# Keys ahead of queries, a buffer of its own for block 3, a copy on another engine, fillers at the rows, and two value projections at another place

## The chip, the cores and the metric

The kernel runs on the 8 cores of one Trainium2 chip, one program per core, each on its own image of the batch. The cores do not exchange data. The metric is the device time of the slowest core in microseconds; three runs of the kernel before gave a median of 819.76 us. A core has five engines with an instruction stream each: TensorE (PE, with its weight loads shown as PEld), VectorE (DVE), ScalarE (ACT), GpSimd (POOL) and SyncE (SP). Every stream runs in order, and the streams meet at semaphores.

## The reference

Four layers on an image x of 64 channels and 64 x 64 pixels (N = 4096). Layers 0, 1 and 3 are attentions over all pixels, layer 2 is a pair of binary 3 x 3 convolutions.

```python
# layer 0: quantised attention, 32 channels in q, k, v
q = conv1x1(xq, fq_weight(wq), bq); k = conv1x1(xq, fq_weight(wk), bk); v = conv1x1(xq, fq_weight(wv), bv)
z = softmax(q @ k, axis=-1) @ v;  out = fq_act(xq + conv1x1(fq_act(z, s_in), fq_weight(wp), bp), s_out)
# layer 1: attention whose scores are themselves exponentials of distances
similarity = exp(-dist_sq / (2 * sigma * sigma));  x = x + softmax(similarity) @ v
# layer 2: two sign convolutions with biases and prelu
# layer 3: attention with a softmax over the other axis, 8 channels in f and g
beta = softmax(f.T @ g, axis=1);  out = gamma * (h @ beta) + x
```

## The kernel before, in words

The 4096 pixels are cut into 4 blocks of 1024 queries (BLOCKS) and the keys into 32 chunks of 128 (CHUNKS). An attention layer is a loop of 4 x 32 steps; each step computes scores of one chunk against one block on PE, exponentials on ScalarE, and the weighing with the values on PE. The sums of the exponentials are shared by PE, VectorE, GpSimd and accumulating transfers that GpSimd issues (`sum_v<-probs`). The exponentials lie in a ring of six buffers (`probs`): a step's exponentials wait until the weighing and the sum of the step six before are done.

The order of all work is written out by hand. Time is counted in slots; a slot has no fixed length, it is only the order in which each engine's stream is written. `START[L]` is the slot of layer L's first step (START[0] = 12, and START[1], MIDDLE, START[3] follow from it). `TASKS[slot]` and `MAXIMA[slot]` hold what is done beside the steps. In a slot PE does its score, then the rows of a block's maxima (`ROWS_OF_MAXIMA`), then the slot's maxima, the weighing of two or more slots before, and last the tasks; ScalarE does a slot's tasks one slot later and VectorE two slots later.

*Start.* For each block j of layer 0, PE projects queries and keys (`project`, L951), ScalarE rounds them to 16 bits into `high` (`first_parts`, L797), VectorE takes the remainder into `low` (`second_parts`, L1376), and these parts are placed into `q[0]` and `k[0]`: block 0 by copies on ScalarE and VectorE, blocks 1 to 3 by 12 transfers each on SP's queue, four to `q` and four to `k` out of `high`, two and two out of `low` (L593 to L600), on one semaphore per block. `high` and `low` have two buffers, so block 3 waits in `first_parts` until block 1's twelve transfers have landed. Then come the 32 wide maxima of the first block of queries (`wide_maximum`, L1185): four groups of eight, one per block of keys; each is three matmuls in layer 0 (two in layer 3), a ScalarE pass (`find_excess`, L868) and a VectorE pass (L1291). The value projections (`transposed_values`, L980; ScalarE takes them, L787) of blocks 1 to 3 stand behind groups two, three and four. VectorE's own maxima (L1414) and GpSimd's parts (L685 to L669) follow, PE turns the parts to rows (L988), ScalarE copies them into `q[0]`, and the first score (L1079) can run. At layer 0's first rows PE runs eight filler matmuls (`warm`, L944), at layer 3's none.

*End of layer 1.* The last block's weighings (L1132) fill `ps_o`. VectorE copies it to `unnorm` (`take_weighted`, L617), takes the reciprocal of the sums (`invert`, L1508), PE spreads it (`spread_inverses`, L1176, after eight fillers for this block), and VectorE multiplies (`divide`, L1518). The convolutions of layer 2 follow.

*Start of layer 3.* Value projections of blocks 0 and 1 stand beside the wide maxima (slots m+16 and m+17 of `lay_out_middle`, m+17 holding group one); those of blocks 2 and 3 stand in the loop, at START[3] + 2 and + 5 (`lay_out_rest`). VectorE adds the rows into the keys (`shift_queries`, L1421).

Of the kernel before, what the change touches and what calls it, by code (L numbers as in the profile page):

```python
# [26 lines left out]
F16 = mybir.dt.float16  # L27
# [7 lines left out]
D = 32  # L35
P = 128
HALF = 512
# [116 lines left out]

START = {0: 12}
START[1] = START[0] + STEPS
# [50 lines left out]
def lay(slot, *task):  # L207
    TASKS[slot].append(task)


def lay_out_start():

    for j, (slot, bank, at) in enumerate(((2, SPARE, 3), (2, SUMS, 5), (3, SPARE, 6), (3, SUMS, 7))):
        if j >= 2:
            lay(slot, "warm", 12, 3)
        lay(slot, "qk", 0, j, bank)
        lay(at, "v", 0, j, None, MAX_BANK + j % 2)
    lay_out_wide_maxima(0, (4, 5, 6, 7))

# [21 lines left out]
def lay_out_maxima(L):  # L241

    for j in range(BLOCKS):
# [4 lines left out]
        if j:  # L248
            for n, lo, hi in maxima_by_slot(L, j):
                MAXIMA[start + n] += [(L, j, i) for i in range(lo, hi)]  # L250


def lay_out_rest(L):

    for slot, j in ((2, 2), (5, 3)):
        lay(START[L] + slot, "v", L, j, None, SPARE)

# [28 lines left out]
def lay_out_middle():  # L286
# [23 lines left out]
    lay(m + 16, "v", 3, 0, None, SPARE)  # L310
    lay(m + 17, "v", 3, 1, None, SUMS)
    lay_out_wide_maxima(3, (m + 17, m + 18, m + 19, m + 20))

# [5 lines left out]
lay_out_maxima(3)  # L319
lay_out_rest(3)  # L320

# [20 lines left out]
def program(nc, a_x, a_wall, a_fq, a_conv, a_convn, a_vec, a_cst, out):  # L342
    ctx = ExitStack()
    with ctx:
# [153 lines left out]
        tile_ready = sem("tile_ready")  # L498
        placed = {L: [sem(f"placed_{L}_{j}") for j in range(BLOCKS)] for L in (0, 1)}
        v_ready = sems("v_ready")  # L500
# [38 lines left out]

        def high_places(L, j):  # L540

            n = block_number(L, j) % 2
            return [(dst[row:row + D, pixels(j, t)], high[64 * t + D * i:64 * t + D * (i + 1), n, :])
                    for t in range(2) for i, dst, row in ((0, q[L], 0), (0, q[L], D), (1, k[L], 0), (1, k[L], 2 * D))]

        def low_places(L, j):

            n = block_number(L, j) % 2
            return [(dst[row:row + D, pixels(j, t)], low[64 * t + D * i:64 * t + D * (i + 1), n, :])
                    for t in range(2) for i, dst, row in ((0, q[L], 2 * D), (1, k[L], D))]  # L550

# [28 lines left out]
        def _(sp):  # L580
# [8 lines left out]
            sp.dma_start(conv_whole, a_convn).then_inc(conv_loaded, 16)  # L589
            for L in (0, 1):  # L590
                for j in range(BLOCKS):

                    if (L, j) in PLACED_BY_ENGINES:  # L593
                        continue
                    sp.wait_ge(high_ready[L], j + 1)
                    for dst, src in high_places(L, j):
                        sp.dma_start(dst, src).then_inc(placed[L][j], 16)
                    sp.wait_ge(low_ready[L], j + 1)
                    for dst, src in low_places(L, j):
                        sp.dma_start(dst, src).then_inc(placed[L][j], 16)  # L600
            for j in range(BLOCKS):
# [183 lines left out]
        def _(act):  # L785
# [3 lines left out]
            def first_parts(L, j, at):  # L789

                n = block_number(L, j)
                if n > 1:

                    before = block_before(L, j, 2)
                    act.wait_ge(placed[before[0]][before[1]], PLACED)
                act.wait_ge(proj_ready[L], j + 1)
                act.activation(high[:, n % 2, :], landing(at), ACT.Identity, bias=v(V_BQK[L])).then_inc(high_ready[L], 1)  # L797
                if (L, j) in PLACED_BY_ENGINES:
                    act.wait_ge(high_ready[L], j + 1)
                    for dst, src in high_places(L, j)[1::2]:  # L800
                        act_copy(dst, src).then_inc(placed[L][j], 16)

# [95 lines left out]
            for slot in range(SLOTS):  # L898
# [21 lines left out]
                if before and before[0] == 1 and before[1] % 2 == 0:  # L920
                    second_exp(before[1])
                for L in (0, 3):
                    take_weighted(act, act_copy, slot, L)
# [8 lines left out]
        def _(pe):  # L932
# [85 lines left out]
            def task(kind, *of):  # L1018
# [19 lines left out]
                elif kind == "wp":  # L1038
# [11 lines left out]
                    reader[at] = (end_ready, j + 1)  # L1050

            def score(L, g):
                j, c = g // CHUNKS, g % CHUNKS
                if L == 1:
                    into(2 * (g % 2), 2 * (g % 2) + 1)
                if c == 0:

                    pe.wait_ge(rows_taken[L], {0: 2, 1: 4, 3: 1}[L] * (j + 1))
                if g == 0 and L != 1:

                    pe.wait_ge(pool_ready, KEYS_STEP)
                if g < CHUNKS and c % QCHUNKS == 0:
                    if L == 3:
                        pe.wait_ge(tile_ready, 2 * (c // QCHUNKS) + 2)
                    else:
                        pe.wait_ge(placed[L][c // QCHUNKS], PLACED)
                    if L == 1 and c:

                        pe.wait_ge(rows_taken[1], 4 * (c // QCHUNKS + 1))
# [97 lines left out]
            def spread_inverses(L, j):  # L1167

                if L == 1 and j == BLOCKS - 1:
                    warm(8, 2)  # L1170
                into(SPARE)
# [13 lines left out]
            def wide_maximum(L, i):  # L1185
# [4 lines left out]
                if qc == 0:  # L1190
                    if L == 3:
                        pe.wait_ge(tile_ready, 2 * keys + 2)
                    else:
                        pe.wait_ge(placed[L][keys], PLACED)
                if i == 0:
# [16 lines left out]
            def maximum(L, j, i):  # L1212
                if j == 0:
                    wide_maximum(L, i)
                    return

                qc, kg = maximum_of(L, i)
                at = max_bank(L, i)
# [23 lines left out]
            for slot in range(SLOTS):  # L1242
# [3 lines left out]
                if slot in ROWS_OF_MAXIMA:  # L1246
                    L, j = ROWS_OF_MAXIMA[slot]
                    into(*(SPARE,) if L == 0 else (MAX_BANK, MAX_BANK + 1))
                    if L == 0 and j == 0:
                        warm(8, SUMS)  # L1250
# [27 lines left out]
        def _(dve):  # L1278
# [88 lines left out]
            def second_parts(L, j, at):  # L1367

                n = block_number(L, j)
                if L == 1 and j in ON_VECTOR:  # L1370
                    before = block_before(L, j, 2)
                    dve.wait_ge(placed[before[0]][before[1]], PLACED)
                    dve.wait_ge(proj_ready[L], j + 1)
                    ts(high[:, n % 2, :], landing(at), v(V_BQK[L]), None, ALU.add).then_inc(high_ready[L], 1)
                dve.wait_ge(high_ready[L], j + 1)
                stt(low[:, n % 2, :], landing(at), v(V_BQK[L]), high[:, n % 2, :], ALU.add, ALU.subtract).then_inc(low_ready[L], 1)  # L1376
                if (L, j) in PLACED_BY_ENGINES:
                    for dst, src in high_places(L, j)[0::2]:
                        dve.tensor_copy(dst, src).then_inc(placed[L][j], 16)
                    dve.wait_ge(low_ready[L], j + 1)  # L1380
                    for dst, src in low_places(L, j):
                        dve.tensor_copy(dst, src).then_inc(placed[L][j], 16)
                    dve.wait_ge(placed[L][j], PLACED)
                    ts(negated[0:PARTS, :], q[0][0:PARTS, 0:BLOCK], -1.0, None, ALU.mult).then_inc(negated_ready[0], 1)
# [172 lines left out]
            for slot in range(SLOTS):  # L1557
# [9 lines left out]
                for L in LAYERS:  # L1567
                    before = attention_step(slot, VECTOR_LAG[L])
                    if before and before[0] == L:
                        vector_part_of_sums(*before)  # L1570
                take_weighted(dve, dve.tensor_copy, slot, 1)
                if slot in inversions:
# [117 lines left out]
```

## Time and profile before

| | us |
|---|---|
| median of three runs | 819.76 |
| the profiled execution | 818.13 |
| its span, first to last instruction, slowest core | 816.2 |
| PE busy | 758.0 |
| GpSimd busy | 610.2 |
| ScalarE busy | 596.8 |
| VectorE busy | 504.7 |

A busy time counts an engine's instructions, without its waits. Matmuls are pipelined and the ends of their records are modelled. In a timeline, the name after the line is the operation, then output <- inputs, and in square brackets how long the engine had been idle before and what ended that idle time. The granted clock (PEclk) is TensorE's, 1.00 being 2.4 GHz and 0.50 being 1.2 GHz.

### The profile page before, as it was taken

What the parts mean: (1) busy time and instruction counts of PE and PEld (TensorE: products, weight loads), DVE (VectorE), ACT (ScalarE), POOL (GpSimd) and SP (SyncE); (2) the same over time, 40 slices, a digit from 0 to 9 for tenths busy, and PEclk for the clock granted to TensorE, in tenths of its full rate; (3) what the DMA queues carried; (4) which work ended last, traced back from release to release, by engine and by line L of the source; (5) the groups of instructions that cost most, each with busy time, mean ns of one, the idle gap of its engine ahead of it and who ended that gap; (6) DMA issues with size and microseconds to landing.
All of it is one profiled execution on the core that took longest, in us unless ns stands there. A gap on an engine that the chain in (4) does not pass through costs nothing.

```text
span 816.2 us, 13133 instructions; the slowest of 8 cores (813.0 to 816.2 us)
## 1 busy us (share of the span) xinstructions
PE 758.0 (93%) x4931; PEld 223.1 (27%) x4931; DVE 504.7 (62%) x742; ACT 596.8 (73%) x849; POOL 610.2 (75%) x420
## 2 busy tenths in 40 slices
PE   5889999999989889999999999988899989989997
PEld 2243333333333313221122221253232222222222
DVE  7779878877736665059340030188969879788362
ACT  1566665675687699999999999546857657657683
POOL 8708889779769776879889899642069788788595
PEclk9999999999999999999999999999979999999999
DMA  5104835836810000000000000000008638358242
GB/s 140 38 23 107 163 76 129 173 73 133 166 32 8 14 1 21 1 1 0 1 1 1 0 1 1 1 1 1 1 26 167 117 101 157 67 135 161 53 84 46
DMA packets 17632, 49.46 MB, mean 61 GB/s; under 512 B 3104, under 2 KB 5792, under 8 KB 17568
## 3 DMA queue, kind: packets, MB, share of 16 engines
q0 software_dynamic: 11520, 41.95, 24.9%
q1 hardware_dynamic: 6048, 6.67, 3.0%
q8 instruction: 39, 0.64, 0.3%
q14 instruction: 25, 0.20, 0.1%
HBM read 2.86 MB, written 1.05 MB: 5 GB/s over the span
## 4 chain that ended last, share of the span: by engine, by line
PE 58%; issue 12%; DVE 11%; ACT 9%; POOL 8%; DMA 1%; SPq 0%; ACTq 0%; DVEq 0%; POOLq 0%
PE ps_o L1132 20%; PE ps_s L1079 11%; PE ps_o L1108 9%; PE ps_m L1225 6%; POOL sum_p L708 6%; ACT probs L892 4%; PE ps_s L1225 3%; PE ps_d L1145 3%; ACT sim L912 2%; DVE sim L1291 2%; ACT probs L917 1%; DVE padded L557 1%; DVE maxes L1296 1%; PE ps_d L980 1%; PE ps_d L1176 1%
## 5 line engine op out<-in xcount | busy, mean ns | idle before, releaser
L708 POOL TENSOR_TENSOR sum_p<-sum_p,probs 128x1024 f32<-128x1024 f32 x171 | 428.3, 2505 | 36.8 <-ACT probs L917 17.7
L917 ACT ACTIVATE probs<-ps_s 128x512 f32<-128x512 f32 x512 | 276.9, 596 | 134.5 <-PE ps_s L1079 127.3
L1132 PE MATMUL ps_o<-probs,values 128*64 128x512 f32 x1024 | 279.1, 624 | 13.9 <-ACT probs L892 9.6
L1296 DVE TENSOR_REDUCE maxes<-ps_m 128x1 f32<-128x512 f32 x252 | 167.4, 685 | 30.9 <-PE ps_m L1225 27.5
L1079 PE MATMUL ps_s<-q,k 128*128 128x512 f16 x512 | 155.5, 384 | 4.5 <-ACT probs L917 2.9
L912 ACT ACTIVATE sim<-ps_s 128x1024 f32<-128x1024 f32 x128 | 130.1, 1094 | 7.3 <-PE ps_s L1079 7.2
L892 ACT ACTIVATE probs<-sim 128x2048 f32<-128x2048 f32 x64 | 126.8, 1982 | 2.0 <-POOL sum_p L708 1.9
L1296 DVE TENSOR_REDUCE maxes<-ps_s 128x1 f32<-128x512 f32 x132 | 90.7, 687 | 24.9 <-PE ps_s L1225 15.9
L1225 PE MATMUL ps_m<-k,q 96*128 96x512 f16 (+1 forms) x252 | 86.9, 394 | 3.3 <-DVE maxes L1296 2.8
L1108 PE MATMUL ps_o<-probs,values 128*32 128x256 f32 x1024 | 82.3, 393 | 0.3 <-ACT unnorm L787 0.3
L617 DVE COPY unnorm<-ps_o 128x512 f32<-128x512 f32 x4 | 2.8, 692 | 127.6 <-PE ps_d L1145 83.5
L1132 PEld LDWEIGHTS ps_o<-probs,values 128*64 128x64 f32 x1024 | 51.4, 135 | 101.2 <-issue 56.7
L728 POOL DMA_DIRECT2D sum_v<-probs x67 | 64.6, 972 | 16.1 <-ACT probs L917 12.9
L1079 PEld LDWEIGHTS ps_s<-q,k 128*128 128x128 f16 x512 | 36.9, 97 | 119.6 <-issue 44.0
L1548 DVE TENSOR_TENSOR sum_v<-sum_v,probs 128x1024 f32<-128x1024 f32 x26 | 51.1, 1964 | 24.5 <-ACT probs L917 15.8
L708 POOL TENSOR_TENSOR sum_p<-probs 128x1024 f32<-128x1024 f32 x12 | 29.3, 2445 | 49.3 <-ACT probs L917 34.2
L1079 PE MATMUL ps_s<-k,q 32*128 32x512 f16 x256 | 52.0, 395 | 1.2 <-ACT probs L917 1.2
L1225 PE MATMUL ps_s<-k,q 96*128 96x512 f16 (+1 forms) x132 | 51.6, 391 | 0.8 <-DVE maxes L1296 0.6
L1225 PEld LDWEIGHTS ps_m<-k,q 96*128 96x128 f16 (+1 forms) x252 | 20.9, 94 | 75.5 <-DVE maxes L1296 66.3
L685 POOL TENSOR_SCALAR own<-own 128x8 f32<-128x8 f32 x8 | 3.7, 466 | 48.2 <-DVE own L1414 48.2
L1108 PEld LDWEIGHTS ps_o<-probs,values 128*32 128x32 f32 x1024 | 20.3, 108 | 52.4 <-issue 38.7
L1291 DVE CUSTOM_DVE_ANT_0 sim<-ps_s,sim 128x512 f32<-128x512 f32 x44 | 29.0, 688 | 8.9 <-ACT sim L868 8.3
(222 smaller groups left out, 732.0 us busy)
## 6 DMA issues: line engine op xcount, KB each, us to landing
sum_v<-probs POOLq DMA_DIRECT2D x80, 512.0 KB, 4.6
xin<-in_x SPq DMA_DIRECT2D x4, 256.0 KB, 7.6
out<-x SPq DMA_DIRECT2D x4, 256.0 KB, 3.4
q<-high SPq DMA_DIRECT2D x28, 32.0 KB, 1.9
k<-high SPq DMA_DIRECT2D x28, 32.0 KB, 1.9
x<-in_convn SPq DMA_DIRECT2D x1, 576.0 KB, 8.6
q<-low SPq DMA_DIRECT2D x14, 32.0 KB, 2.1
k<-low SPq DMA_DIRECT2D x14, 32.0 KB, 2.4
```

Source lines behind the costliest of these rows:

```text
L708: tt(total[:, :], other, probs_of(L, g), ALU.add).then_inc(pool_sum[L], 1)
L728: pool.dma_start(total, probs_of(L, g), accum_op=ALU.add).then_inc(queue_sum[L][chain], 16)
L892: act.activation(probs[:, to:to + 2, :], sim[:, at:at + 2, :], ACT.Exp).then_inc(probs_ready[1], 1)
L912: act.activation(sim[:, g % 4, :], s_tile(g), ACT.Exp).then_inc(sim_ready, 1)
L917: act.activation(probs_of(L, g)[:, bank(t)], landing(score_bank(L, g, t)), ACT.Exp)\
L1079: mm = pe.matmul(ps_s[:, at, :], keys, queries, start=True, stop=True)
L1108: mm = pe.matmul(ps_o[D * a:D * (a + 1), col:col + width], left, right[:, a * width:(a + 1) * width], start=(c == 0 and n == 0), stop=(las ...
L1132: mm = pe.matmul(ps_o[half(t), :], values[L][:, c, :], probs_of(L, g)[:, bank(t)], start=(c == 0), stop=(c == CHUNKS - 1))
L1225: pe.matmul(landing(at), left, right, start=True, stop=True).then_inc(max_ready[L], 1)
L1291: dve.tensor_tensor_reduce(excess(i), landing(pair_banks(i)[0]), excess(i), 1.0, LEAST, ALU.add, ALU.max, maxes[:, at:at + 1]).then_inc(ma ...
L1296: dve.tensor_reduce(maxes[:, at:at + 1], landing(max_bank(L, i)), AX.X, ALU.max).then_inc(max_taken[L], 1)
L1548: tt(total, other, probs_of(L, g), ALU.add).then_inc(vector_sum[L], 1)
```

## The change

- START[0] is 13, and layer 0's wide maxima stand in slots 5 to 8 instead of 4 to 7. The projections keep their slots. So VectorE does the `low` parts of blocks 2 and 3 ahead of group one, and the value projections of blocks 1, 2 and 3 stand behind groups one, two and three.
- In layer 0 SP's queue places the keys of blocks 1 to 3 first and their queries after that, with a semaphore per block for each (`keys_placed`, `queries_placed`). Wide maxima and scores wait for keys; the maxima and scores of a block of queries wait for its queries.
- Block 3 of layer 0 has its `high` and `low` in a part of `x1` that is free until later, and waits for no transfer.
- The copy of layer 1's last block to `unnorm` is on ScalarE instead of VectorE, and the eight fillers in `spread_inverses` are gone.
- At the first rows of layer 3, too, eight fillers run.
- The value projections of blocks 2 and 3 of layer 3 move from START[3] + 2 and + 5 to m + 18 and m + 19.

```diff
-START = {0: 12}
+START = {0: 13}
...
-    lay_out_wide_maxima(0, (4, 5, 6, 7))
+    lay_out_wide_maxima(0, (5, 6, 7, 8))
...
-def lay_out_rest(L):
-
-    for slot, j in ((2, 2), (5, 3)):
-        lay(START[L] + slot, "v", L, j, None, SPARE)
...
     lay(m + 17, "v", 3, 1, None, SUMS)
+    lay(m + 18, "v", 3, 2, None, SPARE)
+    lay(m + 19, "v", 3, 3, None, SUMS)
...
+        def high_of(L, j):
+
+            if L == 0 and j == BLOCKS - 1:
+                return x1[:, bank(j)].bitcast(F16)[:, 0:HALF]
+            return high[:, block_number(L, j) % 2, :]
...
+        def wait_for_buffer(eng, L, j):
+
+            if L == 0:
+                if j == 2:
+                    eng.wait_ge(keys_placed[0], PLACED)
+                return
+            if j >= 2:
+                eng.wait_ge(placed[j - 2], PLACED)
+            else:
+                eng.wait_ge(keys_placed[2 - j], PLACED // 2)
+                eng.wait_ge(queries_placed[2 - j], PLACED // 2)
...
+            for kind, landed in ((1, keys_placed), (0, queries_placed)):
+                for j in range(1, BLOCKS):
+                    sp.wait_ge(high_ready[0], j + 1)
+                    for dst, src in high_places(0, j, (kind,)):
+                        sp.dma_start(dst, src).then_inc(landed[j], 16)
+                    sp.wait_ge(low_ready[0], j + 1)
+                    for dst, src in low_places(0, j, (kind,)):
+                        sp.dma_start(dst, src).then_inc(landed[j], 16)
...
             def first_parts(L, j, at):
 
-                n = block_number(L, j)
-                if n > 1:
-
-                    before = block_before(L, j, 2)
-                    act.wait_ge(placed[before[0]][before[1]], PLACED)
+                wait_for_buffer(act, L, j)
                 act.wait_ge(proj_ready[L], j + 1)
...
-                for L in (0, 3):
+                for L in (0, 3) if slot < START[1] + (BLOCKS - 1) * CHUNKS + WEIGH_LAG[1] else LAYERS:
                     take_weighted(act, act_copy, slot, L)
...
+            def wait_for_keys(L, j):
+
+                if L == 1:
+                    pe.wait_ge(placed[j], PLACED)
+                else:
+                    pe.wait_ge(keys_placed[j], PLACED // 2 if j else PLACED)
...
+                if L == 0 and j and c == 0:
+                    pe.wait_ge(queries_placed[j], PLACED // 2)
...
             def spread_inverses(L, j):
 
-                if L == 1 and j == BLOCKS - 1:
-                    warm(8, 2)
                 into(SPARE)
...
+                if L == 0 and i == 0:
+                    pe.wait_ge(queries_placed[j], PLACED // 2)
                 qc, kg = maximum_of(L, i)
...
-                    if L == 0 and j == 0:
+                    if j == 0:
                         warm(8, SUMS)
...
-                take_weighted(dve, dve.tensor_copy, slot, 1)
+                if slot < START[1] + (BLOCKS - 1) * CHUNKS + WEIGH_LAG[1]:
+                    take_weighted(dve, dve.tensor_copy, slot, 1)
```

## Rows read from the trace of the kernel before

**Rows 1.** The page, part 1: busy us (share of the span) xinstructions.
```profile
PE 758.0 (93%) x4931; PEld 223.1 (27%) x4931; DVE 504.7 (62%) x742; ACT 596.8 (73%) x849; POOL 610.2 (75%) x420
```

**Rows 2.** Timeline, start: us, duration, engine line operation, out<-in, count [idle before <-releaser].
```profile
22.07 1.22 SPq L597 DMA_DIRECT2D q<-high  x2
...
28.14 1.07 PE L951 MATMUL ps_o<-xq,wall 64*64 64x512 f32 x4 [1.33 <-POOL xq L646]
...
31.24 0.69 ACT L797 ACTIVATE high<-ps_o,vec 128x512 f16<-128x512 f32 x1 [5.13 <-DMA k<-low]
...
32.56 0.69 DVE L1291 CUSTOM_DVE_ANT_0 sim<-ps_s,sim 128x512 f32<-128x512 f32 x1 [5.03 <-ACT sim L868]
...
37.48 0.75 DVE L1376 SCALAR_TENSOR_TENSOR low<-ps_d,vec,high 128x512 f16<-128x512 f32 x1
...
47.67 0.59 SPq L600 DMA_DIRECT2D k<-low  x1
```

**Rows 3.** Timeline, second half of the wide maxima of layer 0, VectorE and PE.
```profile
44.66 0.69 DVE L1291 CUSTOM_DVE_ANT_0 sim<-ps_s,sim 128x512 f32<-128x512 f32 x1 [0.88 <-ACT sim L868]
...
49.95 1.10 PE L980 MATMUL ps_m<-wall,xq 128*128 128x64 f32 x8 [1.31 <-DVE maxes L1291]
...
52.26 0.69 DVE L1291 CUSTOM_DVE_ANT_0 sim<-ps_s,sim 128x512 f32<-128x512 f32 x1 [2.37 <-ACT sim L868]
...
56.91 1.89 PE L944 MATMUL ps_o<-filler 128*128 128x512 f16 x8
...
57.53 0.19 DVE L1414 TENSOR_REDUCE own<-maxes 128x8 f32<-128x32 f32 x1
...
60.46 0.60 PE L1079 MATMUL ps_s<-q,k 128*128 128x512 f16 x2 [0.77 <-ACT q L787]
```

**Rows 4.** Timeline, end of layer 1.
```profile
524.03 1.94 PE L1132 MATMUL ps_o<-probs,values 128*64 128x512 f32 x8
...
526.12 0.69 DVE L617 COPY unnorm<-ps_o 128x512 f32<-128x512 f32 x1 [44.07 <-PE ps_o L1132]
...
529.73 0.69 DVE L1518 TENSOR_TENSOR zt<-unnorm,ps_d 128x512 f32<-128x512 f32 x1 [1.26 <-PE ps_d L1176]
```

**Rows 5.** Timeline, end of layer 3.
```profile
809.16 1.94 PE L1132 MATMUL ps_o<-probs,values 128*64 128x512 f32 x8
...
809.30 1.76 DVE L1508 RECIPROCAL inverses<-ps_d 128x256 f32<-128x256 f32 x1 [9.64 <-PE ps_d L1145]
...
812.31 0.69 DVE L1518 TENSOR_TENSOR zt<-unnorm,ps_d 128x512 f32<-128x512 f32 x1 [1.26 <-PE ps_d L1176]
```

**Rows 6.** Timeline, VectorE, between groups one and two of layer 3's wide maxima.
```profile
576.89 0.69 DVE L1291 CUSTOM_DVE_ANT_0 sim<-ps_m,sim 128x512 f32<-128x512 f32 x1 [0.77 <-ACT sim L868]
```

**Rows 7.** Busy per stretch: PE, PEld, DVE, ACT, POOL, then granted clock, DMA, GB/s.
```profile
550.00:555.00 5.00, 3.03 (x24) 1.45 (x24) 4.83 (x8) 2.88 (x4) 1.77 (x2) 1.00 0.00 0
...
592.00:594.00 2.00, 1.09 (x9) 0.48 (x9) 0.36 (x1) 0.00 (x0) 0.61 (x3) 0.51 0.00 0
...
602.00:603.00 1.00, 1.00 (x8) 0.60 (x9) 0.07 (x1) 0.06 (x1) 0.27 (x1) 0.86 0.00 0
```

**Rows 8.** Timeline, PE, start of layer 3's loop.
```profile
592.91 0.62 PE L988 MATMUL ps_m<-ident,own_parts 128*32 128x128 f16 x8 [2.65 <-POOL own_parts L669]
...
598.09 1.97 PE L1132 MATMUL ps_o<-probs,values 128*64 128x512 f32 x4
...
608.17 1.08 PE L1132 MATMUL ps_o<-probs,values 128*64 128x512 f32 x4
...
609.71 1.08 PE L1132 MATMUL ps_o<-probs,values 128*64 128x512 f32 x4
```

**Rows 9.** DMA issues of 605 to 650: KB each, median us to landing.
```profile
sum_v<-probs POOLq DMA_DIRECT2D x12, 512.0 KB, 4.9
```

**Rows 10.** Timeline, GpSimd and ScalarE, first steps of layer 3.
```profile
604.17 4.79 POOL L708 TENSOR_TENSOR sum_p<-sum_p,probs 128x1024 f32<-128x1024 f32 x2 [1.89 <-ACT probs L917]
...
615.49 1.08 ACT L917 ACTIVATE probs<-ps_s 128x512 f32<-128x512 f32 x2 [0.25 <-PE ps_s L1079]
```

## What the change should do to the time

> **What bounds the kernel now.** I read the page first: TensorE (PE) is busy for 93% of the span [rows 1], so in the long loops time goes only where PE's stream gets shorter or its clock changes. The diff, though, touches three short stretches in which PE waits, so I read the timeline of each: the start, the end of layer 1, the start of layer 3. In each the question is which wait ends last. After each of them the work runs on in the same order, so that what is saved there moves everything behind it.
>
> At the start the chain runs over VectorE's 32 wide maxima (four groups of eight, one per block of keys). The first one starts at 32.56, because ScalarE's `high` of block 3 starts only at 31.24, after 5.13 us of waiting for a transfer of `k<-low`, although PE's projection of that block was over at 28.14 + 1.07 = 29.21 [rows 2]. At the end of layer 1 the chain is: last weighing, VectorE's copy, VectorE's reciprocal, PE's spread, the multiply [rows 4]. At layer 3's start PE waits 2.65 us for the row parts, and just then its granted clock falls to the lower level, 1.2 GHz (0.51 in 592 to 594, back at 0.86 in 602 to 603) [rows 7, 8].
>
> **Part 1, the start (keys first, own buffer, START 13).** *Removed:* ScalarE's wait before block 3's `high`. It can start at 29.26. VectorE now does both remaining `low` parts ahead of the first maximum: the second of them waits for `high`, which ends at about 29.95 (0.69), and takes 0.66 (the distance of 37.48 to the next at 38.14, one of two such rows) [rows 2]. The first maximum thus starts at about 30.62 in place of 32.56: 1.94 us gained. The same two `low` parts leave the gap between groups one and two: 2 x 0.66 = 1.32 gained.
>
> *Added:* the shift by a slot puts a value projection (PE L980, then ScalarE's copy) into each of the three gaps between groups; before, two gaps held one and the third came behind group four. The two known gaps cost VectorE 0.88 and 2.37 [rows 3]. The large one arises because PE waited for VectorE to drain the bank: the projection starts at 49.95, the next maximum at 52.26, 2.31 later. Which price the new gaps have depends on the bank that each projection takes. The first takes a bank that ScalarE frees, but the next pair of maxima wants the same bank, so it waits for the copy too: 0.88 + 0.4 = 1.3. The second waits for the last maximum but one: 2.37 less one maximum (0.6) = 1.8. The third waits for ScalarE, which runs about one maximum ahead: 1.6. Sum 4.7 against 3.25, 1.45 lost; bounds 3 x 0.88 = 2.6 and 3 x 2.37 = 7.1. Behind its new gap group two also runs at PE's pace, as groups three and four do (52.26 to 57.53 for eight, 0.65 each, against 37.48 - 32.56 for eight, 0.61 each): 0.3 lost. Net: 1.94 + 1.32 - 1.45 - 0.3 = **1.5 us**; with the bounds, from a loss of 0.9 to a gain of 3.6.
>
> *Order of transfers:* SP issues one in some 0.6 us [rows 2]; the 18 of the keys start at 22 as now, wait for the last `low` at 30.7, and end near 36. Blocks 1, 2 and 3 are wanted from about 37, 44 and 51 on, so keys-first alone is worth nothing here: before, block 1's keys had landed by 31.2 for use at 38.8. The 18 transfers of the queries end where the last ends now, near 47.7 + 0.6 [rows 2], and the next block's maxima begin at 57: hidden by 9 us. The rest of the start, own maxima at 57.53 to the first score at 60.46 [rows 3], stays 2.9 long. The eight fillers there (1.89, at 56.91) now start some 1.5 us ahead of their old place and end about 1 us before the rows; what that can cost is a rival below.
>
> **Part 2, the end of layer 1 (copy on ScalarE, no fillers in the spread).** PE's last weighings end at 524.03 + 1.94 = 525.97; the multiply starts at 529.73, 3.76 later, since the reciprocal stands behind VectorE's copy of 526.12 [rows 4]. Layer 3's end has already the form that layer 1 gets: the reciprocal (1.76) starts at 809.30 under the last weighings, which end at 809.16 + 1.94 = 811.10, and the multiply starts at 812.31, 1.21 later [rows 5]. Gain 3.76 - 1.21 = **2.5 us**. ScalarE's copy is hidden by PE's spread inside those 1.21; ScalarE has nothing else there. The eight fillers removed (1.9) had filled the wait for the reciprocal, which is gone. If the reciprocal were not covered, 0.6 (the copy alone) would be left.
>
> **Part 3, layer 3's start (values of blocks 2 and 3 moved, fillers at the rows).** *Moved values:* each now stands between two groups of wide maxima, as block 1's did, where VectorE idled 0.77 [rows 6]. Two more: 1.5 lost; nothing if hidden, 2 x 2.37 = 4.7 at worst [rows 3]. *Fillers:* eight at 0.22 (1.89 with the drain) [rows 3] run inside PE's wait of 2.65 [rows 8], so they delay nothing; without this cover they would cost 1.7. With them PE's remaining idle there is below 1 us. In 550 to 555 PE was busy for only 3.03 of 5 us and the granted clock stayed 1.00 [rows 7]; so I take it that the clock holds here.
>
> *What the higher clock gives:* from the first weighing (598.09) to the sixth (609.71) pass 11.62 us, with both value projections among them; at full clock one step takes 1.54 (608.17 to 609.71) [rows 8], five take 7.7: 3.9 gained, the two projections included. The rows ahead of it (0.62 [rows 8]) ran at half clock too, as did the first scores: halving the rows alone gives 0.3 more, halving two scores as well (0.60 a pair at full clock [rows 3]) some 0.7; I take 0.7. That makes 4.6 on PE. But the partial sums have to follow: GpSimd had 1.89 us idle before the adds at 604.17; without it and with an earlier first add its chain comes some 2.3 earlier [rows 10]. Its first queue copy follows those adds at 608.96, lands 4.9 later at 613.9 [rows 9], and ScalarE needs that buffer, chunk 5's, for chunk 11 at 615.49 [rows 10]: 1.6 to spare. The sums thus allow 2.3 + 1.6 = 3.9, less than PE's 4.6, so I take 3.9. Net 3.9 - 1.5 = **2.4 us**; bounds: 4.6 - 0 = 4.6 and 0 - 1.5 = -1.5 (the clock falls all the same, or the sums bind at once).
>
> **Sum.** 1.5 + 2.5 + 2.4 = 6.4 us. The profiled execution took 818.13 (span 816.2, 1.93 around it), so 811.7; the median of the runs is 819.76, 1.63 above it, so the forecast for the median is **813.4**.
>
> **Rivals.**
> (a) *Layer 3's gain is handed back to the sums.* GpSimd's chain with its queue is the bound of the block, and PE waits for buffers later. For it: only 1.6 us to spare. Against it: ScalarE's and PE's waits there name each other, none a transfer. Part 3 becomes -1.5 + about 1.5, that is 0: 819.76 - 4.0 = 815.8.
> (b) *Fillers that end before the rows hold no clock* (the other side). Place: PE's wait for the rows at both layer starts; in layer 0 they now end earlier than they did. If PE's clock falls to 1.2 GHz there too, layer 0 pays what layer 3 pays now, about 4.6, and layer 3's moved values cost about what they save in its loop, so part 3 is 0: 819.76 - 1.5 - 2.5 + 4.6 = 820.4, slower than before. It decides as soon as the windows behind both rows show 0.50. Against it: the gaps of 550 to 555 [rows 7].
> The Trainium skill (TensorE: Matmul & The Clock Gate, Part 1) says that throttled is the default state and that the activity monitor runs free of the kernel's start, so the same gap may cost the clock in one place and not in another; by that rule this rival keeps a chance although a gap of the same size did no harm elsewhere, and the trace bears out only the two levels.
> (c) *More than forecast.* The gaps of the start cost 0.88 each and the sums keep up: 3.6 + 2.5 + 4.6 = 10.7: 809.1.
> (d) *The start gives nothing* because the three projections drain VectorE at the full 2.37 each: -0.9 in place of 1.5: 819.76 - 4.0 = 815.8.
>
> **How the numbers follow.** The forecast (three gains near their size; alone 811 to 815.5) gets 0.58, (a) 0.13, (b) 0.08, (c) 0.11, (d) 0.10. The forecast, (a), (c) and (d) lie between 809 and 816; with the unknown bounds of parts 1 and 3 and the spread of the runs the range is 808.0 to 818.0, which leaves (b) out and the ends of (c). Two per cent, about what a measurement can tell from no change, is 16.4 us: faster needs 803.4 or less, beyond even (c) with everything hidden, 0.04; slower needs 836, 0.02; within 0.94.
>
> **What would show it.** Start: ScalarE's `high` of block 3 near 29.3 without a wait on a transfer; first maximum near 30.6; three VectorE gaps of 1.3, 1.8 and 1.6; own maxima near 56. Layer 1: multiply some 1.2 us after the last weighing. Layer 3: granted clock 1.00 in all windows behind the wide maxima, two more VectorE gaps near 0.8, and a first ScalarE wait for a queue sum about chunk 11. I am wrong if the clock falls behind layer 0's or layer 3's rows, if a value projection drains VectorE in more than one gap, or if a stretch that I took as carried along unchanged (layer 1's loop, the convolutions) has another length.

## The result and the profile after

The changed kernel takes 815.34 us (median), 0.9939 of the time before, with a 95% interval of 0.9923 to 0.9955. A second session gave 814.90 and 0.9940 [0.9927, 0.9952]. So by the ratio 5.0 us were saved where 6.4 were forecast (the two medians taken together, 819.55 and 815.34, lie 4.2 apart): inside the range, within 2%, and faster, since the interval leaves 1 out. Some executions of any of these kernels fall into a slower state in which one die or both run at a lower clock; the medians are over all executions, the ratios and their intervals over the others alone. The steps behind the forecast did not all hold.

The profiled execution took 814.17 us; its slowest core is again core 4, and all rows below are of it unless another is named. PE's busy time has hardly changed (757.6 against 758.0), so what went on this core is idle time [rows 1]:

```profile
PE 757.6 (93%) x4931; PEld 223.7 (28%) x4931; DVE 500.2 (62%) x741; ACT 597.6 (74%) x850; POOL 610.1 (75%) x420
```

**The start.** The timeline of PE, ScalarE and VectorE (start, duration, engine, line, operation, idle time before it and what ended it):

```profile
28.60 1.07 PE L970 MATMUL ps_o<-xq,wall 64*64 64x512 f32 x4
...
29.73 0.69 ACT L816 ACTIVATE x<-ps_o,vec 128x512 f16<-128x512 f32 x1 [2.96 <-PE ps_o L970]
...
30.45 0.75 DVE L1402 SCALAR_TENSOR_TENSOR x<-ps_o,vec,x 128x512 f16<-128x512 f32 x1 [2.89 <-ACT x L816]
...
37.66 0.69 DVE L1319 CUSTOM_DVE_ANT_0 sim<-ps_m,sim 128x512 f32<-128x512 f32 x1 [1.43 <-ACT sim L887]
...
44.61 0.69 DVE L1319 CUSTOM_DVE_ANT_0 sim<-ps_s,sim 128x512 f32<-128x512 f32 x1 [1.72 <-ACT sim L887]
...
51.37 0.69 DVE L1319 CUSTOM_DVE_ANT_0 sim<-ps_s,sim 128x512 f32<-128x512 f32 x1 [1.52 <-ACT sim L887]
...
56.63 0.19 DVE L1440 TENSOR_REDUCE own<-maxes 128x8 f32<-128x32 f32 x1
```

ScalarE no longer waits for a transfer [rows 2]: what ends its wait is PE's projection. That projection came 0.46 later than before on this core (28.60 against 28.14). The granted clock was low in its start (0.77 in 20 to 30, against 1.00 on the other seven cores), and I take that as the reason. The three gaps come to 4.67 here and are the same to 0.01 on all eight cores; the own maxima start at 56.63 against 57.53 [rows 3].

**The end of layer 1** [rows 4] now reads like that of layer 3 [rows 5]:

```profile
523.04 1.94 PE L1160 MATMUL ps_o<-probs,values 128*64 128x512 f32 x8
523.23 1.76 DVE L1534 RECIPROCAL inverses<-ps_d 128x256 f32<-128x256 f32 x1 [42.18 <-issue]
...
525.08 0.60 ACT L810 ACTIVATE unnorm<-ps_o 128x512 f32<-128x512 f32 x1 [3.65 <-PE ps_o L1160]
...
526.25 0.69 DVE L1544 TENSOR_TENSOR zt<-unnorm,ps_d 128x512 f32<-128x512 f32 x1 [1.26 <-PE ps_d L1202]
```

The weighings end at 524.98 and the multiply follows 1.27 later, in place of 3.76.

**Layer 3's start.** First PE's timeline, then the busy time per stretch with the granted clock (columns as in [rows 7]):

```profile
588.75 1.89 PE L963 MATMUL ps_o<-filler 128*128 128x512 f16 x8 [0.27 <-ACT sim L887]
591.04 0.41 PE L1007 MATMUL ps_m<-ident,own_parts 128*32 128x128 f16 x8 [0.40 <-POOL own_parts L692]
...
595.84 1.97 PE L1160 MATMUL ps_o<-probs,values 128*64 128x512 f32 x4
...
605.48 1.08 PE L1160 MATMUL ps_o<-probs,values 128*64 128x512 f32 x4
```

```profile
588.00:590.00 2.00, 1.73 (x8) 0.71 (x8) 1.97 (x9) 0.71 (x2) 0.00 (x0) 1.00 0.00 0
590.00:592.00 2.00, 1.36 (x12) 0.42 (x10) 0.52 (x2) 0.00 (x0) 0.65 (x3) 1.00 0.00 0
592.00:594.00 2.00, 1.32 (x8) 0.40 (x8) 2.00 (x5) 0.98 (x3) 0.00 (x0) 1.00 0.00 0
594.00:596.00 2.00, 1.73 (x9) 0.46 (x9) 2.00 (x5) 1.64 (x5) 0.78 (x1) 0.65 0.00 0
596.00:598.00 2.00, 2.00 (x8) 0.24 (x8) 1.04 (x2) 0.53 (x2) 1.92 (x2) 0.50 0.00 0
...
602.00:604.00 2.00, 2.00 (x16) 0.60 (x16) 1.59 (x4) 1.17 (x4) 1.92 (x2) 1.00 0.00 0
```

The fillers cut PE's wait to 0.40, and through the rows the clock stays at 1.00. Then it falls all the same, from about 594.6 to 601.4: the weighings start at half clock (1.97 instead of 1.08 [rows 8]). All eight cores show such a fall between 590 and 610.

The moved value projections show as two more gaps of VectorE between groups of wide maxima, as long as the one that stood there before [rows 6]:

```profile
573.40 0.69 DVE L1319 CUSTOM_DVE_ANT_0 sim<-ps_m,sim 128x512 f32<-128x512 f32 x1 [0.77 <-ACT sim L887]
...
579.15 0.69 DVE L1319 CUSTOM_DVE_ANT_0 sim<-ps_s,sim 128x512 f32<-128x512 f32 x1 [0.77 <-ACT sim L887]
...
584.89 0.69 DVE L1319 CUSTOM_DVE_ANT_0 sim<-ps_s,sim 128x512 f32<-128x512 f32 x1 [0.77 <-ACT sim L887]
```

And late in the block ScalarE has a wait that the kernel before had on no core there, for a queue's sum:

```profile
629.07 2.26 ACT L936 ACTIVATE probs<-ps_s 128x512 f32<-128x512 f32 x4 [0.44 <-DMA sum_v<-probs]
```

Such waits stand in the first block of seven of the eight cores, 0.44 to 3.50 us in all on a core, the first of them between 619 and 630.

The same steps on all cores, from the timelines (us). An instant is the median of the eight cores' instants, a length the difference of two such medians: the own maxima of layer 0; the end of layer 1 (from the multiply of its block 2 to that of block 3); layer 3's way in (from that multiply to its own maxima, with the moved values); its first block (to the own maxima of block 1); the last multiply of the kernel.

| kernel | own maxima | end of layer 1 | way in | first block | last multiply |
|---|---|---|---|---|---|
| before | 57.21 | 53.41 | 61.94 | 50.08 | 810.88 |
| after | 55.80 | 50.97 | 63.67 | 46.45 | 805.42 |
| after, second profile | 55.88 | 50.97 | 63.65 | 46.57 | 806.40 |
| layer 1's end alone | 57.06 | 50.95 | 61.93 | 50.03 | 808.39 |
| start alone | 55.42 | 53.40 | 61.94 | 51.03 | 810.59 |
| after, no fillers in layer 3 | 55.62 | 50.94 | 63.65 | 46.75 | 805.30 |
| after, values back | 55.84 | 50.95 | 61.94 | 49.73 | 806.17 |
| after, clock held | 55.78 | 50.97 | 63.66 | 46.67 | 808.21 |

The two profiles of the changed kernel show what a column can tell: the end of layer 1 and the way in repeat to a few hundredths, the own maxima and the first block to about 0.1, the last multiply only to 1.0. The own maxima carry the scatter of the projection ahead of them. Counted from the start of PE's projection of block 3, they start 29.4 us later on all eight cores before (57.53 - 28.14 on core 4) and 28.03 later on all eight after: part 1 gains 1.36 there.

For the first block, single cores scatter more. Core by core it took 48.77 to 51.46 (mean 50.26) over the 24 cores of the three profiles with the layer 3 of before, 46.32 to 47.41 (46.75) over the 48 of the six with the changed layer 3, and 46.43 to 47.36 (46.96) over the 24 of the three without its fillers. A step of some 3.5 us is clear there; a few tenths in one profile are not.

### The profile page after: what moved, and what is told of

It reads as the page before. It is cut to its first block, busy times and chain, and to the rows that moved or that the text cites. A ratio compares the mean times of both kernels' runs of the same rounds, so it can differ in the third digit from the quotient of the medians.

```text
span 812.4 us, 13136 instructions; the slowest of 8 cores (807.0 to 812.4 us)
## 1 busy us (share of the span) xinstructions
PE 757.6 (93%) x4931; PEld 223.7 (28%) x4931; DVE 500.2 (62%) x741; ACT 597.6 (74%) x850; POOL 610.1 (75%) x420
## 4 chain that ended last, share of the span: by engine, by line
PE 57%; issue 16%; POOL 11%; DVE 9%; ACT 7%; DMA 1%; ACTq 0%; POOLq 0%; DVEq 0%
PE ps_o L1160 19%; PE ps_s L1107 9%; PE ps_o L1136 8%; PE ps_m L1253 6%; POOL sum_p L731 6%; PE ps_s L1253 4%; ACT probs L911 3%; PE ps_d L1173 3%; DVE sim L1319 2%; ACT sim L931 2%; DVE maxes L1324 1%; DVE padded L576 1%; ACT probs L936 1%; PE ps_s L963 1%; PE ps_d L1202 1%
## 5 line engine op out<-in xcount | busy, mean ns | idle before, releaser
L1534 DVE RECIPROCAL inverses<-ps_d 128x256 f32<-128x256 f32 x8 | 14.0, 1754 | 62.5 <-issue 42.2
```

## The experiments

All ratios are to the kernel before in the same session, with 95% intervals.

**One part at a time.** Layer 1's end alone, on the kernel before (the fillers ahead of the spread go, and for the last block the copy goes to ScalarE):

```diff
-                for L in (0, 3):
+                for L in (0, 3) if slot < START[1] + (BLOCKS - 1) * CHUNKS + WEIGH_LAG[1] else LAYERS:
...
-                if L == 1 and j == BLOCKS - 1:
-                    warm(8, 2)
...
-                take_weighted(dve, dve.tensor_copy, slot, 1)
+                if slot < START[1] + (BLOCKS - 1) * CHUNKS + WEIGH_LAG[1]:
+                    take_weighted(dve, dve.tensor_copy, slot, 1)
```

> The kernel before with part 2 alone: the copy of layer 1's last block on ScalarE and no fillers in the spread. Theory (the three parts add up, each with its own price): the multiply comes about 1.2 us after the last weighing, all behind it 2.5 us earlier, 817.0 against 819.5. Rival (the removed fillers had kept PE's clock, or the copy was not on the path): no gain, 819 to 821, with a granted clock of 0.50 somewhere between 526 and 560.

815.14 us, 0.9934 [0.9920, 0.9947]: 5.4 us, twice the step. The trace has 2.46 at the step itself (table) and 2.5 at the last multiply. Over the timed executions the mean span of the eight cores fell from 815.6 to 812.1, 3.5 us, and that of the slowest core from 818.3 to 813.3: part of the 5.4 is that the cores lie closer together. Why they do, and where the other 1.0 of the 3.5 comes from, is not settled.

The start alone (the other two parts of the diff undone):

> Part 1 alone: keys ahead of queries, block 3's own buffer, START 13; the end of layer 1 and the start of layer 3 are those of the kernel before. Theory: the first wide maximum 1.9 us after block 3's projection plus 0.6, the own maxima of layer 0 about 1.4 us earlier than before on a core whose clock stays up, 818.0. Rival (the three gaps take the gain, or the clock falls at layer 0's rows on some core, and that core sets the time): 819.5 to 821.

818.93 us, 0.9985 [0.9973, 0.9997]: 1.2 us. The own maxima come 1.8 earlier, and layer 1's end still has 1.6 of it. At the last multiply 0.3 is left, less than that column can tell: layer 3's first block took 51.03 in place of 50.08, and the clock was low there for longer (0.50 to 0.58 in 590 to 600 over the eight cores, 0.50 to 0.66 before). Layer 3 is the same code in both; whether the earlier start has a part in that is not shown.

**What layer 3's fillers are worth.** Taken out there, kept in layer 0:

```diff
-                    if j == 0:
+                    if L == 0 and j == 0:
                         warm(8, SUMS)
```

> The changed kernel without the eight fillers at layer 3's rows. Theory (fillers only put off the fall of the clock and shorten it by some 3.5 us at half rate): the granted clock falls as early as in the kernel before, within about 0.5 us of the own maxima, stays down 7 to 10 us, and the time is 816.5 to 817.5 against 815.3. Rival (the fillers are worth nothing, since the clock falls anyway): 815.3.

814.43 us, 0.9922 [0.9907, 0.9936]: no worse than with them. The clock now falls as the rows start, and is back near 599:

```profile
586.00:588.00 2.00, 0.00 (x0) 0.00 (x0) 1.43 (x7) 0.09 (x1) 0.38 (x2) 1.00 0.00 0
588.00:590.00 2.00, 1.18 (x13) 0.52 (x13) 0.98 (x2) 0.00 (x0) 0.27 (x2) 0.69 0.00 0
590.00:592.00 2.00, 1.66 (x9) 0.38 (x8) 1.90 (x4) 1.33 (x3) 0.00 (x0) 0.50 0.00 0
...
598.00:600.00 2.00, 2.00 (x12) 0.39 (x8) 1.29 (x2) 1.08 (x2) 2.00 (x1) 0.75 0.00 0
```

The fillers move the low stretch behind the rows; on the first block they save 0.3 in these two profiles (46.75 against 46.45), 0.2 in the mean over all cores above.

**What the moved values are worth.** Those of blocks 2 and 3 put back into the loop:

```diff
-    lay(m + 18, "v", 3, 2, None, SPARE)
-    lay(m + 19, "v", 3, 3, None, SUMS)
...
+for slot, j in ((2, 2), (5, 3)):
+    lay(START[3] + slot, "v", 3, j, None, SPARE)
```

> The changed kernel with the value projections of blocks 2 and 3 of layer 3 back in the loop, at START[3] + 2 and + 5. Theory: 1.6 us saved beside the wide maxima (two VectorE gaps of 0.77), 2 to 3 us lost in the loop, where each takes PE 1.0 at full and 1.9 at half clock: 816. Rival (the move was the loss in layer 3): 814.

815.34 us, 0.9936 [0.9922, 0.9951]: the time can't tell the two apart. The trace can: the way in is 1.73 shorter without them, the first block 3.28 longer, so that moving them gains 1.55 by the end of that block. The 0.75 that stands at the last multiply is less than the changed kernel's two profiles differ by there. In the loop the first of them falls into the low clock, as it did before the change; PE's timeline of this run:

```profile
593.98 2.06 PE L999 MATMUL ps_d<-wall,x 128*128 128x128 f32 x8
...
600.30 1.16 PE L999 MATMUL ps_d<-wall,x 128*128 128x128 f32 x8
```

Together the two take PE 3.22 there, about what the block is longer by.

**A clock that does hold.** Ten fillers ahead of layer 3's rows, three behind them, two in each of three slots around the first steps:

```diff
-                        warm(8, SUMS)
+                        warm(8 if L == 0 else 10, SUMS)
...
+                    if L == 3 and j == 0:
+                        warm(3, SUMS)
...
+for slot in (-1, 0, 1):
+    lay(START[3] + slot, "warm", 2, SPARE)
```

> The changed kernel with more filler matmuls around layer 3's start: ten in place of eight ahead of the rows, three behind them, and two in each of the last slot before the block and its first two. If what lets the clock fall behind layer 3's rows is that TensorE has too little to do there, the granted clock stays at 1.00 from the own maxima to the first weighings on all or most cores, and the way from the own maxima to the first full-speed step shortens by up to 3.4 us less the fillers' own 1.5: 813 to 814. If the fillers only delay the scores, or the clock falls all the same, the time is 815.5 to 816.5. A third way: the earlier scores wait for the queue's sums, and the time stays at 815 though the clock holds.

815.27 us, 0.9936 [0.9922, 0.9951]: the third way. No core's clock fell between 580 and 620. Busy time per stretch, core 4:

```profile
590.00:592.00 2.00, 2.00 (x17) 0.72 (x14) 0.68 (x1) 0.00 (x0) 0.45 (x2) 1.00 0.00 0
592.00:596.00 4.00, 3.79 (x22) 1.07 (x22) 3.79 (x7) 2.14 (x4) 0.46 (x1) 1.00 0.00 0
596.00:600.00 4.00, 4.00 (x26) 0.89 (x28) 3.66 (x6) 3.25 (x6) 3.92 (x2) 1.00 0.01 4
...
612.00:620.00 8.00, 7.37 (x43) 1.63 (x41) 7.16 (x12) 5.17 (x11) 8.00 (x6) 1.00 0.84 159
```

The first to the sixth weighing take 7.11 (595.92 to 603.03), against 9.64 in the changed kernel (595.84 to 605.48) and 11.62 before. But then ScalarE's timeline shows a new wait:

```profile
609.96 1.08 ACT L938 ACTIVATE probs<-ps_s 128x512 f32<-128x512 f32 x2 [0.29 <-PE ps_s L1109]
612.32 2.06 ACT L938 ACTIVATE probs<-ps_s 128x512 f32<-128x512 f32 x4 [1.28 <-DMA sum_v<-probs]
...
618.96 2.07 ACT L938 ACTIVATE probs<-ps_s 128x512 f32<-128x512 f32 x4 [1.15 <-DMA sum_v<-probs]
622.53 2.06 ACT L938 ACTIVATE probs<-ps_s 128x512 f32<-128x512 f32 x4 [1.50 <-DMA sum_v<-probs]
626.05 2.06 ACT L938 ACTIVATE probs<-ps_s 128x512 f32<-128x512 f32 x4 [1.46 <-DMA sum_v<-probs]
```

The queue's sums are late, and the block takes 46.67, as with the low clock. On all eight cores these waits come to 5.4 to 7.0 us within the block, against 0 to 3.5 in the changed kernel and none before, while ScalarE's idle time there hardly changes (17.0 to 17.8 in all, against 16.6 to 17.7): what it waits for has changed, and not how long. That is the mechanism of the forecast's rival (a), shown: the lead is handed back to the sums. What this run then loses up to the last multiply (808.21 against 805.42 and 806.40) it loses for the most part later; on three cores the clock fell in 630 to 650.

**What the start is made of.** First the slots of before, with own buffer and keys first kept:

```diff
-START = {0: 13}
+START = {0: 12}
...
-    lay_out_wide_maxima(0, (5, 6, 7, 8))
+    lay_out_wide_maxima(0, (4, 5, 6, 7))
```

> The changed kernel with layer 0's wide maxima and steps back in the slots of before (START 12, slots 4 to 7); own buffer and keys first stay. If the shift by a slot costs what the forecast counted (a third gap and a slower second group, 1.75 us), the own maxima end some 1.5 us earlier than in the changed kernel and the time falls to about 813.7. If the third value projection only moves from behind the groups to between them, it costs the same wherever it stands, and the time stays at 815 within 0.5. I take the first for the trace (two gaps, the own maxima 1 us earlier) and about 0.5 us of it for the time, since the projections then stand with the rows.

813.94 us, 0.9926 [0.9914, 0.9937], and own maxima at a median of 55.35, 0.45 earlier than after. Counted from block 3's projection it is 27.59 on seven of eight cores against 28.03 on all, so the shift costs 0.44 net. The expectation counted its price and forgot its other half: in the slots of before the two `low` parts go back between groups one and two. By the forecast's own terms that is 1.45 + 0.3 - 1.32 = 0.43.

Then the order of the transfers (the two loops over kind and block exchanged):

> The changed kernel with the start's transfers placed block by block again (keys, then queries of one block, then the next). The forecast counted keys first as worth nothing: the own buffer alone frees the start. By it the own maxima stand where they stand in the changed kernel (55.8 on the median core) and the time is 815 within 0.7. If the keys of blocks 2 and 3 come too late in that order (SP gives out one transfer in some 0.6 us, twelve a block), VectorE waits before groups three or four and the own maxima come 1 to 3 us later: 816 to 818.

815.36 us, 0.9943 [0.9929, 0.9957], own maxima at 55.78 against 55.80, and 28.03 behind the projection on all eight cores as in the changed kernel: keys first is worth nothing here. With the shift at a loss of 0.44, the own buffer is left as what earns the gain; it was not taken out by itself.

Then the banks of the value projections of blocks 1 to 3: they go to two banks that the wide maxima do not use, in place of two of the ring of six in which these maxima land.

```diff
-        lay(at, "v", 0, j, None, MAX_BANK + j % 2)
+        lay(at, "v", 0, j, None, (MAX_BANK, SPARE, SUMS, SPARE)[j])
```

> The changed kernel with the value projections of layer 0's blocks 1, 2 and 3 landing in banks that no wide maximum uses, in place of the banks of the maxima's ring. If the three gaps of VectorE (1.43, 1.72 and 1.52 in the profiled run of the changed kernel) are the drain and refill of the ring, each shrinks to the time of the projection itself less what the ring holds ahead, some 0.5 to 0.8: 2.3 to 3 us less until the own maxima, and 812.5 for the time. If the gaps are PE's own time for the projection (about 1.0 each) and the queue of maxima behind it, they stay near 1.4 and the time at 815.

812.91 us, 0.9910 [0.9895, 0.9924], a version that beats both kernels. VectorE's three gaps shrink to 0.79 each, and the own maxima come at a median of 53.44, 2.36 earlier than after (25.71 behind the projection on all eight cores, 2.32 less). Core 4:

```profile
36.46 0.69 DVE L1319 CUSTOM_DVE_ANT_0 sim<-ps_m,sim 128x512 f32<-128x512 f32 x1 [0.79 <-ACT sim L887]
...
42.47 0.69 DVE L1319 CUSTOM_DVE_ANT_0 sim<-ps_s,sim 128x512 f32<-128x512 f32 x1 [0.79 <-ACT sim L887]
...
48.49 0.69 DVE L1319 CUSTOM_DVE_ANT_0 sim<-ps_s,sim 128x512 f32<-128x512 f32 x1 [0.79 <-ACT sim L887]
```

So about half of the price of a value projection among the maxima is the drain of the ring that it shares with them (4.67 - 2.37 = 2.30 for the three). The 0.79 that stays in each gap is close to the 0.77 that layer 3's projections cost, which also stand in banks outside the ring; no run takes it apart.

**The other side.** Layer 0's fillers taken out, layer 3's kept (`if L == 3 and j == 0`):

> The changed kernel without the eight fillers ahead of layer 0's rows (those of layer 3 stay). It prices the rival that the clock falls there. If the fillers are what holds it, the clock falls behind layer 0's rows on all eight cores, block 0 of layer 0 (own maxima of block 0 to those of block 1, 47.25 where the clock holds, 48.45 where it fell on a single core) lengthens by 1.2 on all of them, and the time is 816 to 816.5. If the fall costs what the forecast took from layer 3 (4.6), it is 819.5. If the clock does not fall on more cores than with the fillers, the time stays at 815.

816.09 us, 0.9957 [0.9943, 0.9971], 0.75 to 1.2 us above the two readings of the changed kernel (the intervals overlap). The trace is clearer: seven of eight cores lose the clock behind layer 0's rows; core 1:

```profile
56.00:58.00 2.00, 0.98 (x10) 0.48 (x10) 0.00 (x0) 0.36 (x1) 0.65 (x3) 0.78 0.00 0
58.00:60.00 2.00, 1.68 (x5) 0.43 (x4) 1.29 (x2) 1.28 (x3) 0.00 (x0) 0.50 0.00 0
60.00:62.00 2.00, 2.00 (x6) 0.75 (x5) 1.61 (x3) 0.95 (x3) 0.00 (x0) 0.50 0.00 0
62.00:64.00 2.00, 2.00 (x6) 0.46 (x4) 1.56 (x3) 1.38 (x4) 1.17 (x1) 0.52 0.04 8
```

On those seven, block 0 of layer 0 takes 48.39 to 49.75, on the one that kept its clock 47.33: a fall there, as in rival (b), is real, but costs 1.1 to 2.4, not 4.6. With the fillers in place one core of eight lost its clock there in the first profile of the changed kernel (core 0), none in the second, none before. Over all profiles with these fillers it was 7 cores of 72 with START 13, where they end earlier, and none of 32 with START 12, at 1.2 us each: that fits (b)'s reason, but is too few to show it.

**Putting together what pays.** The free banks, without layer 3's fillers:

> The changed kernel with the free banks for layer 0's value projections and without the fillers ahead of layer 3's rows. If the two edits add (ratios 0.991 and 0.9922 against 0.994 for the changed kernel), 0.9893 or 811.5. If leaving out the fillers was only the scatter of a session, it is the 0.991 of the free banks alone, 812.9. I take 812.3.

812.41 us, 0.9906 [0.9891, 0.9920]. And with the slots of before as well:

> The same, and layer 0's wide maxima and steps back in the slots of before (START 12). The free banks make each gap 0.79 instead of some 1.5, and the slots of before leave two gaps instead of three, with the two remaining low parts back between groups one and two. If the third projection behind the groups is hidden by the wait for the rows, the own maxima come 0.8 earlier than with the free banks alone (52.6 on the median core) and the time is 811.5 or a little less; if it only changes place, nothing more than in the run before it.

811.83 us, 0.9902 [0.9888, 0.9916], the lowest time of all, but the three intervals with the free banks overlap nearly whole: only the banks are shown to pay. In the last the own maxima came at 53.61 against 53.39 in the run before it, and block 0 took 47.9 in place of 47.3: by these lengths the third projection only changed its place.

The changed kernel once more, in the session of the banks:

> The changed kernel once more, in one session with the next three, so that pieces and whole stand on one scale. Two parts alone gave ratios of 0.9934 (layer 1's end) and 0.9985 (the start): if they simply add, the whole should be 0.992 or below, about 813.3. If the parts share a gain (the clock's random falls, say, which only the slowest core shows in the time), it stays at the 0.994 first measured, about 815.2. I take 815. The profile should again show the clock falling just behind layer 3's rows on most cores, later than before and for some 7 us at most.

814.90 us, 0.9940 [0.9927, 0.9952]: less gain than the adding up that the expectation named first (the two parts alone gave 5.4 and 1.2), and near the 815 that it took. That each part's reading holds some of the cores' scatter would explain it, but is not shown. The clock fell behind layer 3's rows on all eight cores, as it was expected to.

## Why the forecast held, and where it did not

**Part 1, right.** Three gaps of 1.43, 1.72 and 1.52 were forecast at 1.3, 1.8 and 1.6, and the own maxima came 1.41 earlier in the median where 1.5 were forecast (1.36 behind the projection). The first maximum was late on core 4 (31.11 against 30.6), behind its late projection; on the other cores it lies between 29.72 and 30.75. That keys first alone is worth nothing held too.

**Part 2, right.** 2.44 against 2.5 at the step.

**Part 3, the step that failed** is "so I take it that the clock holds here". PE's wait was covered as counted, and the clock stayed up through the rows, but behind them PE was busy for 1.36 and 1.32 of 2 us, and the clock went to 0.50 for the first weighings. All eight cores show it, which the forecast had named as a sign of being wrong. The row that the step leaned on, 3.03 of 5 us at 1.00 [rows 7], did not carry over. The Trainium skill (TensorE: Matmul & The Clock Gate, Part 1) calls the throttled state the default, which activity releases; the runs fit that (no fall between 580 and 620 on any core with 19 fillers, a fall on all eight with eight).

A second step was mis-assigned: the moved values were priced at a loss of 1.5, with their benefit counted within the clock's 3.9. They cost 1.73 on the way in, nearly as forecast, and gave 3.28 back in the first block, where the low clock had run the first of them. The 3.9 for that block thus came out as 3.63 (50.08 to 46.45), 3.28 of it from the values and 0.35 from the fillers (core by core 3.5, and 0.2 of it from the fillers); less 1.73, part 3 earned 1.9 by the end of the block in place of 2.4. It is near its size by another mechanism, and that is luck. The clock itself had nothing more to give: where it held, the block gained 3.41, as the sums bind; the forecast had named that limit and put it at 3.9. PE's own gain was undersized: from the first to the sixth weighing the held clock took 7.11, not the 7.7 that the forecast counted. The sign that it gave for the sums, a first wait about chunk 11, came later: first in 619 to 630 in the changed kernel, and on one core not at all.

**The rest of the difference.** The medians add up to 1.41 + 2.44 + 1.9 = 5.75; at the last multiply 5.46 stand, and 4.48 in the second profile. What took the rest in layer 3's later blocks is open; the clock falls at their boundaries too, on changing cores, before the change as after it. The timed ratio has 5.0. Of the rivals, (c) and (d) fall with the three gaps, which are neither 0.88 nor 2.37 each; (a) is right as a mechanism once the clock holds, but leaves the block's gain at 3.41 and part 3 at 1.7 (3.41 - 1.72), not at 0. Of (b) the premise, fillers that end before the rows and hold no clock, came true at layer 3's rows on all eight cores, and part 3 was still not 0, since the moved values paid; at layer 0's rows it happened on single cores, at a quarter of its price.

## What to carry to other kernels

Work set among a ring of buffers costs, beyond its own time, the drain of the ring: give it a bank that the ring doesn't use (here 2.4 us for one line). Fillers ahead of a wait covered the wait here, and no more: look at how busy the engine is behind it before counting on the clock. And before counting on a faster engine, follow its consumers' slowest chain: here 2.5 us of lead were gone by the end of the block, taken by a transfer that ScalarE had hardly had to wait for.

## What was not expected of the hardware

- The clock fell behind layer 3's rows although no idle time of PE there was longer than 0.55 us:

```profile
592.32 0.38 PE L1253 MATMUL ps_m<-k,q 32*128 32x512 f16 x1 [0.55 <-DVE k L1447]
...
593.67 0.39 PE L1107 MATMUL ps_s<-k,q 32*128 32x512 f16 x1 [0.37 <-ACT probs L936]
```

- Where the low stretch lies, or whether there is one, hardly mattered: from the rows on, from the first weighings on, or none, the first block took 46.75, 46.45 and 46.67.
- Two parts with clear steps of 2.5 and 1.8 us in the trace changed the time by 5.4 and 1.2 by the ratio: the time is that of the slowest of eight cores, which lies some 2.7 us above their mean in the kernel before (818.3 against 815.6), and the slow cores are those whose clock was low for longest (in the changed kernel's profile cores 0 and 4, 812.3 and 812.4 us, with the lowest mean clocks, 0.987 and 0.985). A gain of 1 or 2 us is better read from the same step on all cores than from the time.
